# A two-layer decoder on one core: the order of work within the attention steps, the constants, and the last mix in pairs

## What was changed

- ScalarE: the copy of k out of PSUM comes before the second exponential; the router's logits and q_bf after it. In the rotated stage q is no longer copied: VectorE rotates it out of PSUM.
- TensorE: in the rotated stage the wait for q_rows before the transposes becomes a wait for the rotation of q.
- GpSimd: in steps that send rows, the send comes first and the layer norm last; the bias add moves behind the norm of its item by one step; the copies to kept become one DMA of the sync queue, and the expert choice stays in r_row. The inner residual add of stage 2 becomes four large adds on VectorE in the first expert stage.
- Sync queue: the row maxima go out in 4 (stage 0: 5) DMAs instead of 6 in the masked stages.
- Setup: fewer and smaller constants, most weights behind the inputs, four constants on ScalarE's queue, half as many fills of shift, an early exponential for ScalarE.
- Last mix: two items to a fetch, a store and a turn.

```diff
-            for dst, src in ((ident, ident_in), (weights, weights_in), (cols, cols_in), (out_bias, out_bias_in),
-                             (row_head, row_head_in), (upper_head, upper_head_in), (rope, rope_in),
-                             (router, router_in), (iotas, iotas_in),
-                             (lower, lower_in)):
-                sp.dma_start(dst[:], src).then_inc(const_in, 16)
-            sp.dma_start(carry[:, :, 0], carry_in).then_inc(const_in, 16)
-            sp.dma_start(masks_f32, masks_in.rearrange("p m c -> p (m c)")).then_inc(const_in, 16)
-            sp.dma_start(key_f32[:], keymask_in.rearrange("o (p f) -> (o p) f", p=128)).then_inc(const_in, 16)
+            for dst, src in ((ident[:], ident_in), (lower[:], lower_in), (masks_f32, masks_in[:, 0:4:2, 0:S]), (iotas[:], iotas_in),
+                             (row_head[:], row_head_in), (key_f32[:], keymask_in.rearrange("o (p f) -> (o p) f", p=128)),
+                             (cols[:], cols_in), (weights[:, 0:4], weights_in[:, 0:4])):
+                sp.dma_start(dst, src).then_inc(const_in, 16)
             for c in range(1, 4):
                 load_x(c)
+            sp.dma_start(weights[:, 4:NW], weights_in[:, 4:NW]).then_inc(weights_in_sem, 16)
...
-                            upto = 31 if STAGES[cn]["mask"] == "window" and quad.stop == S else 32
-                            sp.dma_start(shift[63:128:64, cp, 0, :, quad.start:quad.start + upto], row[:, 0:upto]) \
-                                .then_inc(shift_in[cp], 16)
-                            if quad.start >= 64:
-                                sp.dma_start(shift[63:128:64, cp, 1, :, quad], row).then_inc(shift_in[cp], 16)
+                            low, high = shift[63:128:64, cp, :, 0, quad], shift[63:128:64, cp, :, 1, quad]
+                            if quad.start < 64:
+                                sp.dma_start(low, row).then_inc(shift_in[cp], 16)
+                            elif cn == 0 and quad.stop == S:
+                                sp.dma_start(low[:, :, 0:31], row[:, 0:31]).then_inc(shift_in[cp], 16)
+                                sp.dma_start(high, row).then_inc(shift_in[cp], 16)
+                            else:
+                                sp.dma_start(shift[63:128:64, cp, :, :, quad], row.unsqueeze(1).to_broadcast([H, 2, 32])) \
+                                    .then_inc(shift_in[cp], 16)
+                    if v is not None:
+                        apart(sp, (r_sum_done, vg + 1))
+                        sp.dma_start(kept[:, v, 0:CHOICE.start], r_row[:, (par - SEND) % 4, 0:CHOICE.start]).then_inc(r_kept[(par - SEND) % 4], 16)
...
-                    b, _ = item(t, par, 0)
+                    b, _ = item(t, par, 0, B // 2)
                     if b is not None:
-                        fetch(1, b, par)
-                    b, _ = item(t, par, 3)
+                        apart(sp, (mix_done, 2 * b + (B + 2 - 8)))
+                        sp.dma_start(moved[1][:, 2 * par:2 * par + 2].rearrange("p b k d -> p b (k d)"),
+                                     of_token[1][bass.ts(b, 2)].rearrange("b p w -> p b w")).then_inc(gathered[1][par], 16)
+                    b, _ = item(t, par, 2, B // 2)
                     if b is not None:
-                        sp.wait_ge(mix_done, b + (B + 1))
-                        sp.dma_start(out[bass.ds(b, 1)].rearrange("b t d -> t (b d)"), x_all[:, b, :]) \
+                        sp.wait_ge(mix_done, 2 * b + (B + 2))
+                        sp.dma_start(out[bass.ts(b, 2)].rearrange("b t d -> t b d"), x_all[:, bass.ts(b, 2), :]) \
                             .then_inc(written, 16)
                 rows_are_back(1)
-                steps(sp, 3, body)
-                sp.wait_ge(written, 16 * B)
+                steps(sp, 2, body, B // 2)
...
-                    if a is not None or u is not None or z is not None:
+                    if a is not None and STAGES[an]["rope"] and not (isinstance(a, int) and a == 0):
+                        after(pe, rawk_done, a)
+                        after(pe, qprod_done, a)
+                    elif a is not None or u is not None or z is not None:
...
-                    if k is not None:
-                        exponential(kg, kp, 1)
-
                     if a is not None:
                         after(act, kv_ps, ag + 1)
                         after(act, q_ps, ag + 1)
@@ -807,24 +817,22 @@
                             after(act, r_logit_ps, ug + 1)
                         if STAGES[an]["rope"]:
                             after(act, k_done, ag - 1)
-                            act.activation(raw[:, ap, 2:4, :],
+                            act.activation(raw[:, ap, :, :],
                                            in_bank[:, K_COLS.start:KSW_COLS.stop].rearrange("p (j s) -> p j s", s=S),
                                            ACT.Copy).then_inc(rawk_done, 1)
-                            after(act, qprod_done, a - 1)
-                            act.activation(raw[:, ap, 0:2, :],
-                                           in_bank[:, Q_COLS.start:QSW_COLS.stop].rearrange("p (j s) -> p j s", s=S),
-                                           ACT.Copy).then_inc(rawq_done, 1)
                         else:
                             after(act, score_ps, ag - 3)
                             act.activation(kT[:, a4, :], in_bank[:, K_COLS], ACT.Identity,
                                            bias=col(COL_BK + an)).then_inc(k_done, 1)
-                            if u is not None:
-                                logits(ug, par)
-                            after(act, rowmax_ps, 2 * ag - 2)
-                            act.activation(q_bf[:, ap, :], in_bank[:, Q_COLS], ACT.Identity,
-                                           bias=col(COL_BQ + an)).then_inc(q_bf_done, 1)
-                    elif u is not None:
-                        logits(ug, par)
+                    if k is not None:
+                        exponential(kg, kp, 1)
+                    if u is not None:
+                        on, o, _, _ = router_item(segment, n_, t, par, ROUTER + 4)
+                        logits(u, ug, par, o, layer_of.get(on))
+                    if a is not None and not STAGES[an]["rope"]:
+                        after(act, rowmax_ps, 2 * ag - 2)
+                        act.activation(q_bf[:, ap, :], in_bank[:, Q_COLS], ACT.Identity,
+                                       bias=col(COL_BQ + an)).then_inc(q_bf_done, 1)
...
+            act.activation(rden[:, 0, :], rden[:, 1, :], ACT.Exp).then_inc(warm_done, 1)
...
-                        after(dve, rawq_done, a + 1)
+                        after(dve, q_ps, ag + 1)
+                        after(dve, rawk_done, a + 1)
                         after(dve, qT_done, a - 1)
-                        dve.tensor_tensor(prod[:, ap, 0:2, :], raw[:, ap, 0:2, :], rope[:], ALU.mult) \
+                        dve.tensor_tensor(prod[:, ap, 0:2, :],
+                                          in_bank[:, Q_COLS.start:QSW_COLS.stop].rearrange("p (j s) -> p j s", s=S),
+                                          rope[:], ALU.mult) \
...
+                            dve.wait_ge(resid_done, 3 * B)
+                            for c in range(4):
+                                of = slice(8 * c, 8 * c + 8)
+                                dve.tensor_tensor(x_all[:, of, :], x_all[:, of, :], h_all[:, of, :], ALU.add).then_inc(x_kept, 1)
...
+            def mix_two(j, s):
+
+                dve.wait_ge(gathered[1][s], (j // 4 + 1) * 16)
+                for k, done in ((0, mix_half), (1, mix_done)):
+                    for q in range(2):
+                        b = 2 * j + q
+                        dve.scalar_tensor_tensor(out=x_all[:, b, :], in0=moved[1][:, 2 * s + q, k, :],
+                                                 scalar=weight[:, k, bass.ds(b, 1)], in1=x_all[:, b, :],
+                                                 op0=ALU.mult, op1=ALU.add).then_inc(done, 1)
+                    if k == 0:
+                        dve.wait_ge(mix_half, 2 * j + (B + 2))
...
-            for rows in halves:
-                same, last = ident[rows, rows], ident[rows, rows.stop - 1:rows.stop]
-                for p in range(2):
-                    dve.tensor_scalar(shift[rows, p, 0].rearrange("p h (c q) -> p (h c) q", c=2),
-                                      same.unsqueeze(1).to_broadcast([64, H, 64]), -BIG, None, ALU.mult).then_inc(setup_done, 1)
-                    dve.tensor_scalar(shift[rows, p, 1, :, 0:64], last.unsqueeze(1).to_broadcast([64, H // 2, 64]),
-                                      -BIG, None, ALU.mult).then_inc(setup_done, 1)
-                    dve.tensor_scalar(shift[rows, p, 1, :, 64:128], same.unsqueeze(1).to_broadcast([64, H // 2, 64]),
-                                      -BIG, None, ALU.mult).then_inc(setup_done, 1)
```

(128 more changed lines are left out.)

30 lines of the change are left out of this document (16 added, 14 removed).

## The computation

```python
# layer 0
x = x + attn(ln(x), window=64, causal) @ w_out + b_out        # stage 0
x = x + cross_attn(ln(x), ctx) ...                            # stage 1
h = ln(x) + attn(ln(x)*w+b, causal) ...                       # stage 2, inner residual
x = x + h + moe(ln(h), 16 experts, 2 of 16, capacity)         # experts 0
# layer 1
x = x + attn(rope(q), rope(k), causal) @ Wo                   # stage 3, rotated q and k
x = x + cross_attn(ln(x), ctx) ...                            # stage 4
x = x + moe(ln(x), 8 experts, 2 of 8)                         # experts 1
# attn: softmax(q k^T / sqrt(8) + mask) v, per head
# moe: per token, gate * (gelu(row @ w1 + b1) @ w2 + b2), summed over its two experts
```

## The kernel as it stood

| what | us |
|---|---|
| median of 3 runs (1561.94 to 1567.14) | 1566.12 |
| the profiled execution: its time | 1564.57 |
| the profiled execution: its span | 1562.7 |
| TensorE busy (82% of the span) | 1285.6 |
| VectorE busy (62%) | 963.1 |
| ScalarE busy (54%) | 845.0 |
| GpSimd busy (50%) | 787.1 |
| last constant used by VectorE, at | 14.23 |
| first layer-norm statistics of stage 0, at | 23.04 |
| TensorE busy in 120 to 280 (stages 0 and 1) | 152.22 of 160 |
| TensorE busy in 880 to 1040 (stage 3) | 133.65 of 160 |
| TensorE busy in 1040 to 1200 (stages 3 and 4) | 143.73 of 160 |
| first and last multiply-add of the last mix start at | 1518.31 and 1560.31 |

### Profiler output for the unedited kernel

One profiled execution on the slowest core, in us unless ns is written; L12 is line 12 of the kernel. 1 busy time (PEld: TensorE's weight loads), 2 busy tenths in 40 slices (PEclk: granted clock), 3 DMA queues, 4 the chain that ended last, 5 costly groups with the idle time before them and its releaser, 6 DMA issues.

```text
span 1562.7 us, 45963 instructions
## 1 busy us (share of the span) xinstructions
PE 1285.6 (82%) x13571; PEld 789.4 (51%) x13572; DVE 963.1 (62%) x2536; ACT 845.0 (54%) x1934; POOL 787.1 (50%) x1438
## 2 busy tenths in 40 slices
PE   3999998888998888369967888889988883999950
PEld 1455555555555554247744444445555552577740
DVE  3677777777788888332216777777888884111114
ACT  1566667666776776244414555555776762544410
POOL 2444444444457777715544444334477776254540
PEclk9899999999999999679987999999999995899985
DMA  4111114444211111146620000000011110555534
GB/s 136 44 43 48 42 58 114 109 109 109 70 30 40 35 41 36 35 134 187 192 68 12 19 17 18 18 17 9 15 34 32 28 28 30 140 155 150 145 97 136
DMA packets 109603, 108.66 MB, mean 70 GB/s; under 512 B 29940, under 2 KB 87156, under 8 KB 109236
## 3 DMA queue, kind: packets, MB, share of 16 engines
q1 hardware_dynamic: 100404, 88.60, 20.7%
q0 software_dynamic: 9088, 18.70, 3.3%
HBM read 55.53 MB, written 50.60 MB: 68 GB/s over the span
## 4 chain that ended last, share of the span: by engine, by line
PE 50%; issue 16%; POOL 11%; DVE 9%; ACT 5%; DMA 3%; SPq 2%; POOLq 1%; DVEq 1%; ACTq 0%
PE out_bank L489 16%; PE score L489 15%; PE in_bank L489 8%; PE rowmax L489 6%; DVE negmax L920 4%; POOL expert_in L1345 4%; POOL k_masked L1317 2%; ACT probs L738 2%; POOL rstd L1290 2%; PE in_bank L587 2%; DVE prod L1014 1%; PE rowmax L705 1%; PE out_bank L647 1%; PE in_bank L593 1%; DMA moved<-expert_out 1%
## 5 line engine op out<-in xcount | busy, mean ns | idle before, releaser
L920 DVE TENSOR_REDUCE negmax<-rowmax 128x8 bf16<-128x1024 f32 x320 | 391.4, 1223 | 99.2 <-PE rowmax L489 96.4
L738 ACT ACTIVATE probs<-score 128x1024 f32<-128x1024 f32 x320 | 327.9, 1025 | 86.3 <-PE score L489 85.8
L1257 POOL DMA_INDIRECT expert_out<-rows_out,out_row x156 | 150.6, 966 | 185.8 <-issue 128.2
L1317 POOL TENSOR_TENSOR k_masked<-kT,quad_head 128x512 bf16<-128x512 f32 x160 | 166.3, 1039 | 125.3 <-ACT kT L819 120.7
L872 ACT ACTIVATE hidden<-score,pack 128x512 f32<-128x512 f32 x156 | 106.4, 687 | 149.7 <-PE score L489 148.9
L489 PE MATMUL rowmax<-k_masked,q_bf 32*128 32x512 bf16 x640 | 126.5, 389 | 72.2 <-POOL k_masked L1317 39.5
L489 PE MATMUL out_bank<-probs,v_pair 128*32 128x128 f32 x5120 | 174.8, 277 | 6.1 <-issue 2.9
L489 PE MATMUL score<-q_rows,kT 32*128 32x512 f32 x1280 | 178.0, 625 | 0.0
L1280 POOL TENSOR_SCALAR vareps<-moments 128x1 f32<-128x1 f32 (+1 forms) x174 | 40.1, 230 | 258.0 <-DVE moments L989 239.3
L1345 POOL DMA_INDIRECT expert_in<-r_x,dest x128 | 132.4, 1035 | 55.9 <-issue 55.0
L489 PEld LDWEIGHTS out_bank<-probs,v_pair 128*32 128x32 f32 x5120 | 133.4, 110 | 34.1 <-issue 22.0
(11 more groups left out here) (171 smaller groups left out, 2432.6 us busy)
## 6 DMA issues: line engine op xcount, KB each, us to landing
expert_in<-hidden SPq DMA_DIRECT2D x32, 524.1 KB
tile_rows<-expert_in SPq DMA_DIRECT2D x55, 258.0 KB, 3.7
pack<-in_pack SPq DMA_DIRECT2D x39, 320.0 KB
pack<-in_pack SPq DMA_DIRECT2D x39, 258.0 KB, 3.1
shift<-negmaxT SPq DMA_DIRECT2D x544, 1.0 KB
expert_in<-hidden SPq DMA_DIRECT2D x32, 258.0 KB
moved<-expert_out SPq DMA_DIRECT2D x64, 128.0 KB, 2.0
ctxT<-in_ctx SPq DMA_DIRECT2D x64, 64.0 KB, 2.7
```

The costliest lines, as they stand in the source:

```text
L738: act.activation(probs[:, kp, 2 * PER * pair:2 * PER * pair + 2 * PER, :].rearrange("p h q -> p (h q)"), score[:, 2 * pair:2 * pair + 2, : ...
L920: dve.tensor_reduce(of_pair, rowmax[:].rearrange("p b (h k) -> p b h k", k=S), X_AXIS, ALU.max, negate=True).then_inc(max_done, 1)
L1257: pool.indirect_dma_start(out=eout[l], out_offset=bass.IndirectOffsetOnAxis(ap=out_row[:, par, r:r + 1].bitcast(U32), axis=0), in_=rows_ou ...
L1317: pool.tensor_tensor(k_masked[:, ap], kT[:, a4, :].unsqueeze(1).to_broadcast([128, PER, S]), head_of_row, ALU.mult).then_inc(k_masked_done, 1)
```

## On the chip

Run time went up by 1.7%.

| | us |
|---|---|
| before, median of 4 runs (1561.94 to 1567.14) | 1565.08 |
| after, median of 4 runs (1584.58 to 1609.98) | 1588.43 |
| ratio after to before, 95% interval | 1.0173 [1.0114, 1.0232] |
| the profiled execution after: its time, its span | 1609.98, 1608.2 |

The kernel became 1.7% slower; the interval lies clear of 1. The executions after differ by their granted TensorE clock: two more that were timed took 1595.68 and 1602.34 us, and in order of time the six have a mean clock of 0.906, 0.906, 0.897, 0.892, 0.890 and 0.879. Before, the mean was 0.941.

A forecast was written before the change was run, and what follows sets the result against it. It took different bounds in four places: q_rows waits in the rotated stage, GpSimd in routed steps, the last mix and the setup. 22 + 15 + 11 + 6 - 2 = 52 us gave 1514 us, range 1484 to 1542.

The forecast's parts named there:

- the length of the loop: Routed steps: the loop through the layer norm, last on GpSimd, was put at about 6.5 us, against GpSimd's 6.79 us.
- The copies to kept: Routed steps: two copies to kept, 0.20 us and its neighbour, leave GpSimd, which was taken as the limit.
- the term of 15 us: Routed steps, with GpSimd the limit: 0.25 us less in each of some 60 steps, 15 us gained.
- The rotated stage: Fourth attention stage: a step falls from 8.00 to 7.3 us, 0.7 us in each of 32 steps, 22 us gained.
- The last mix in twos: Last stage, 32 items: from 1.3 us to about 0.95 us an item, 11 us less.
- The setup: Setup, ending at 23.0 us before: less to load and half as many fills of shift give 6 us.
- The four large adds in the first expert stage: First expert stage: four residual adds on VectorE may cost 2 us.
- The rival that I named: Early k copy delays second exponential and score banks 0.4 us in each of 160 steps: 64 us cost, 1578 us; slower 0.02.

## Afterwards

### Why the prediction was wrong

**The main cause.** The kernel was forecast at 1514 us and took 1588.43. The change puts GpSimd's send of the routed rows first in a step and the norm's rstd last, behind k_masked. That makes a ring of what had been side by side: rstd, xn (the normed item), r_x (the rows to send), first exponential, xT (xn transposed), projections, kT (the keys), k_masked, rstd. A routed step grew from 7.20 to about 7.8 us in stage 2 and from 6.79 to 7.4 us in stage 4, and there TensorE's clock then fell to half, and the step took 10.24 us. With the rstd put back first, and all else as changed, the kernel took 1507.18 us against 1588.43: the order costs 81 us, and the rest of the change gains 57 on the 1564.41 us that before took beside it. The new order alone, put into the kernel before, took 1647.42 us against 1565.28, one run each.

**What failed: the length of the loop.** I took GpSimd for the limit of a routed step, put the loop through the norm, for which I had shown no row, at about 6.5 us, and so expected 15 us of gain in some 60 routed steps. The loop measures 7.74 us in stage 2. I had counted norm, xn, transpose, projections, k and k_masked, but not what stands between these links in each engine's own order. On ScalarE these are the copies r_x (0.58 us and a small one) and the first exponential (1.00 us), between xn and xT: in a step of stage 2 the transpose of xn ends at 563.33 us of the trace, those of r_x and att, which xT waits for too, at 564.02, and xT starts behind the exponential at 564.34, 1.0 us late. On GpSimd these are the two sends and the bias add: in the same step they end 0.3 us after kT is there, and hold k_masked. Without the two, 7.74 - 1.0 - 0.3 makes 6.4 us, an estimate, and about what I had put. Before, in stage 4, ScalarE was done with the exponential and had been idle for 0.75 us when the transposes let xT start; the exponential cost nothing. The Trainium skill says in "TensorE: Matmul & The Clock Gate", under "Architectural detail", that ScalarE and VectorE are strict FIFO. The trace agrees: no xT overtakes the exponential ahead of it.

The runs show that the order of norm and send is to blame. Which of the two strands into k_masked, through kT or through the sends, sets the step is only read from the trace: no run shortened one alone. With k copied late again the changed kernel took 1636.65 us, which fits a strand through kT with little to spare, but there the clock fell in stage 2 too. Where I forecast a gain of 15 us, stages 2 and 4, which route, lost 86 us in the profiled execution, itself 21.5 us slower than the median.

**What I had left out: the clock.** I priced every step at the clock of before. In stage 4 of the kernel after, a pair of matmuls that takes 0.49 us at full clock took 0.80 us right behind a wait of 1.59 us for xn, recovered, and took 0.80 us again from a wait of 1.00 us two steps later to the end of the stage; from 1150 to 1300 us TensorE was busy all the time at a granted clock of 0.50. Eight needless matmuls in each routed step of that stage, put where TensorE waits for xn, kept the clock at 0.99 and made the kernel 38 us faster (1550.09 us). The clock explains most of stage 4's loss in the profiled executions (272.1 us against 219.9 with those matmuls and 202.4 with the order put back). The Trainium skill, in "TensorE: Matmul & The Clock Gate" under "HAM oscillation", ties such falls to an idle gap between matmuls. Here the clock fell behind waits of 1.59 and 1.00 us, which agrees in kind; but in stage 2 of the same execution waits of 1.63 and 1.00 us left it full. The Trainium skill says on the same page, under "What's actually happening", that activity releases the throttle. The first fall agrees: it was over within one step. The second differs: the clock stayed at 0.50 although TensorE was busy without a break, and the measurement decides. Which property of the stretch decides, these runs don't show.

**The copies to kept, right in count and worth nothing.** I expected GpSimd to save their 0.2 us each. They keep the routing result, and stood between dest (the places of the rows) and the first indirect DMA that sends them. From the end of dest to that DMA there are 0.83 us in the kernel before (1226.36 to 1227.19), with the copies in it, and 0.83 us without them. They had stood in the shadow of that gap. With the order put back, stage 4's step is 6.81 us against 6.79 before. In stage 2, the residual add that left GpSimd is real: 6.8 against 7.20 us. So even without the ring the term of 15 us would have been about 6: with the order put back, stage 2 gains 7.3 us and stage 4 loses 1.6.

**What was right.** The rotated stage: 22 us expected (7.3 us a step), 29.5 measured: in the mean its step was 8.09 us before, not the 8.00 that I had read, and 7.12 after. The last mix in twos: 11 expected, 13 measured. The setup: 6 and 7.4. The four large adds in the first expert stage: 2 expected; with the order put back the stretch from stage 2 to stage 3 takes 211.6 us against 209.6. With the 7 us of stage 2 they make up 55 of the 57 us. That 1507 us is close to the 1514 that I had forecast for the whole is in part luck: the rotated stage gave 7 us more than forecast, the routed steps 9 us less.

**The rival that I named was the wrong one.** I feared that the early k copy would hold up the second exponential in all steps, at 64 us. Stages 0 and 1 are unchanged to 0.1 us a step with the early copy, and putting k back late, where it isn't rotated, made the changed kernel slower still: 1636.65 us. What copying k early is worth with the norm first was not measured.

### What to carry to other kernels

When an in-order engine's work is reordered, walk the ring that the new order closes through every engine, and count all that stands in front of each link in that engine's own order, not only the links. Work that feeds the next item (here rstd and xn) goes ahead of work that nobody in the step waits for (here the send). And price a step that gets longer twice: for its own length, and for the clock that TensorE may lose in it; a few matmuls without use, put in TensorE's wait, tell the two apart.

### What I had not expected of the hardware

- The clock can stay at its lower level with TensorE busy throughout: 150.00 of 150 us busy at a granted clock of 0.50, and no return for some 210 us, from 1134 to 1344. In the same stage with the order put back, it held 1.00.
- A wait of TensorE does not by its length tell whether the clock falls: behind 1.00 us at 1130.87 it fell for the rest of stage 4, behind 1.63 us at 453.64, in stage 2, it did not.
- A step 0.65 us longer at full clock became 3.45 us longer (10.24 against 6.79), because of that level.
- From the end of dest to the indirect DMA that reads it 0.83 us pass on GpSimd, with or without two copies between them.
